# A graph network on one core: records by ScalarE's queue, five slots for rows, weights and masks, two waits in place of four

## What was changed

The records and the edge features are loaded from ScalarE's queue, three groups ahead, after the exponential of a group; the destination logits are loaded by SyncE beside the rows, and counted with them. Rows, keys, masks and weights have five slots (one for each group of a round) in place of three. TensorE waits before an adjacency window for two counters in place of four, and ScalarE evacuates the counts ahead of the weights. The window keys are worked out from the window's node in place of a table of their own, and small lists move in memory to make room.

```diff
-KEY = 512
+KEY = 510
+KPN = KEY // WN
...
-        rows_sl = new(P, GS, WG, CH, XC)
+        rows_sl = new(P, NG, WG, CH, XC)
...
-        ckey = new(P, GS, WG * CH)
+        ckey = new(P, NG, WG * CH)
...
-        coh = new(P, GS, WG * CH, WN)
+        coh = new(P, NG, WG * CH, WN)
...
-        grh = new(P, GS, WG * CH, WH)
+        grh = new(P, NG, WG * CH, WH)
...  win_sync
                 for g in range(NG):
-                    wait_reg(sp, rec_used[g], b + layer * B)
-                    if g in ADJ[layer]:
-                        wait_reg(sp, adj_used[g], b)
-                    offs = offsets_sync(b, g)
-                    for w in range(WG):
-                        sp.dma_start(rec_sl[:, g, w, :], edge_rows(rec_d, offs[w])).then_inc(rec_loaded[g], 16)
-                        if g in ADJ[layer]:
-                            sp.dma_start(ef_sl[:, built_before(layer, g), w, :], edge_rows(a["edge_features"], offs[w])).then_inc(adj_loaded[g], 16)
-                    sp.dma_start(er_sl[:, g, :], er_d[...]).then_inc(rec_loaded[g], 16)
                     blocks = sp.value_load(need_row[...], min_val=1, max_val=NBLK)
                     wait_reg(sp, s("msg_ready"), blocks + layer * NBLK)
-                    done = b * NG + (NGR * layer + former_group(g) + 1)
+                    done = b * NG + (NGR * layer + g - NG + 1)
                     if not (isinstance(done, int) and done <= 0):
                         wait_reg(sp, s("win_psum"), done)
+                    sp.dma_start(er_sl[:, g, :], er_d[...]).then_inc(rows_loaded[g], 16)
...  win_vector, keys
-            v.tensor_tensor(ckey[...], r[:, :, :, 0], bc(wk, 2, CH), ALU.subtract)
+            v.scalar_tensor_tensor(ckey[...], bc(wn, 2, CH), -float(KPN), r[:, :, :, 0], ALU.mult, ALU.add)
...
-                        wait_some(d, s("adj_psum"), windows_before(layer, b, built_through(layer, former_group(x)) * WG))
+                        if x in ADJ[layer]:
+                            wait_some(d, s("adj_psum"), windows_before(layer, b, built_through(layer, x) * WG - cycle(layer)))
...  win_tensor
                 pe.wait_ge(s("adj_evacuated"), windows_before(layer, b, max(0, n - 2)))
-                pe.wait_ge(s("cnt_evacuated"), windows_before(layer, b, max(0, n - 2)))
-                pe.wait_ge(s("onehot_made"), windows_before(layer, b, n + 1))
                 pe.wait_ge(s("rows_weighted"), windows_before(layer, b, n + 1))
...  win_scalar
+                act_(stage_c[...], cb[...], ACT.Copy).then_inc(s("cnt_evacuated"), 1)
                 act_(stage_w[...], wb[...], ACT.Copy, scale=1.0 / LOW).then_inc(s("hi_evacuated"), 1)
-                act_(stage_c[...], cb[...], ACT.Copy).then_inc(s("cnt_evacuated"), 1)
...
+            def records(b, x):
+                wait_reg(act, rec_used[x], b + layer * B)
+                if x in ADJ[layer]:
+                    wait_reg(act, adj_used[x], b)
+                offs = offsets(mybir.EngineType.Activation, b, x)
+                for w in range(WG):
+                    act.dma_start(rec_sl[:, x, w, :], edge_rows(rec_d, offs[w])).then_inc(rec_loaded[x], 16)
+                    if x in ADJ[layer]:
+                        act.dma_start(ef_sl[:, built_before(layer, x), w, :], edge_rows(a["edge_features"], offs[w])).then_inc(adj_loaded[x], 16)
...
+            for x in range(AHEAD):          # AHEAD = 3
+                records(0, x)
...
                     act.wait_ge(s("logits_made"), b * NG + (ng + g + 1))
-                    wait_some(act, s("win_psum"), b * NG + (ng + former_group(g) + 1))
-                    act_(flat(grh[:, g % GS]), flat(gd[:, g % GS]), ACT.Exp).then_inc(s("exp_made"), 1)
+                    wait_some(act, s("win_psum"), b * NG + (ng + g - NG + 1))
+                    act_(flat(grh[:, g]), flat(gd[:, g % GS]), ACT.Exp).then_inc(s("exp_made"), 1)
                     act.dma_start(max_d[...], top_b[...]).then_inc(top_stored[g % 2], 16)
+                    if g + AHEAD < NG:
+                        records(b, g + AHEAD)
+                    elif not (isinstance(b, int) and b == B - 1):
+                        records(b + 1, g + AHEAD - NG)
                     for n in todo[1:-1]:
                         evacuate(b, n)
```

More of the change, by code:

```diff
@@ L136, in build @@
         seg_t = new(EF, N)
+        nover, cum, offv = (at(seg_off + i * 640, NT, NW) for i in range(3))
+        lists = arena[2 * F // 2:2 * F // 2 + 1, seg_off + 1920:seg_off + 1920 + 6 * 640 + 2 * NBLK].bitcast(I32)
+        ptr_row = lists[:, 0:NW + 1]
+        items = lists[:, 640:640 + 4 * NW]
+        need_row = lists[:, 5 * 640:5 * 640 + NW]
+        pace_row = lists[:, 6 * 640:6 * 640 + 2 * NBLK].rearrange("p (l j) -> p l j", j=NBLK)
         small_off = top[0]
         win_node = new(P, NW)
[L139 to L142, removed]
         fixed = top[0]
@@ L150, in build @@
         idx_cur = new(P, RING, BK).bitcast(I32)
-        need_row = new(1, NW).bitcast(I32)
-        pace_row = new(1, 2, NBLK).bitcast(I32)
         er_sb = new(NT, T, H)
@@ L224, in build @@
         assert top[0] <= oh_top, (top[0], oh_top)
-        nover, cum, offv = (at(items_off + i * 640, NT, NW) for i in range(3))
         xT_sb = at(seg_off, F, N)
@@ L263, in build @@
         segb = new(EF, BN)
-        assert top[0] <= fixed, (top[0], fixed)
-        top[0] = fixed
+        top[0] = max(top[0], fixed)
         per_node = new(NT, T, QC)
@@ L312, in build @@
             "ga_stored gat_psum gat_y gat_tanh gat_h gat_hT gat_hTc gat_v gat_xt "
-            "gat_done conv_w we_made pn_copied pn_psum pn_evac out_stored ln_var ln_std passed_sp passed_pool "
+            "gat_done conv_w we_made pn_copied pn_psum pn_evac out_stored ln_var ln_std passed_sp passed_pool passed_act "
             "ov_cleared ov_zeroed ex_loaded ex_psum ex_done cnt_evacuated low_free top_x top_xt top_xb x_hl x_low cv_self cv_psum cv_aggc cv_y cv_ev cv_yT cv_yTc cv_f cv_done bn_sum bn_mean bn_var bn_std "
@@ L320, in build @@
         msg_stored = [sem(f"msg_stored{i}") for i in range(RING)]
-        rows_loaded = [sem(f"rows_loaded{i}") for i in range(GS)]
+        rows_loaded = [sem(f"rows_loaded{i}") for i in range(NG)]
         top_stored = [sem(f"top_stored{i}") for i in range(2)]
@@ L351, in wait_reg @@
             eng.wait_ge(semaphore, value)
-            eng.sem_inc(s(f"passed_{'sp' if eng is nc.sync else 'pool'}"), 1)
+            eng.sem_inc(s(f"passed_{'sp' if eng is nc.sync else 'act' if eng is nc.scalar else 'pool'}"), 1)
         def rounds(eng, count, peel=True):
@@ L359, in rounds, with rounds_to_last @@
                 yield i
+        def rounds_to_last(eng, count):
+            yield 0
+            with eng.Fori(1, count - 1) as i:
+                yield i
+            yield count - 1
         def range_from_one(eng, count):
@@ L446, in table_sync, with offsets @@
             sp.dma_start(table_rows(), xt).then_inc(s("table_stored"), 16)
-        def offsets_sync(b, g):
+        def offsets(engine, b, g):
             return nc.values_load_multi_w_load_instructions(
-                ptr_row[0:1, bass.ds(b * (NG * WG) + g * WG, WG)], engines=(mybir.EngineType.SP,), min_val=0, max_val=EP - CAP,
+                ptr_row[0:1, bass.ds(b * (NG * WG) + g * WG, WG)], engines=(engine,), min_val=0, max_val=EP - CAP,
                 skip_runtime_bounds_check_because="a start is a count of edges of at most E = 200000, and E + CAP is below EP")[1]
@@ L458, in win_sync @@
                 for g in range(NG):
-                    wait_reg(sp, rec_used[g], b + layer * B)
-                    if g in ADJ[layer]:
-                        wait_reg(sp, adj_used[g], b)
-                    offs = offsets_sync(b, g)
-                    for w in range(WG):
-                        sp.dma_start(rec_sl[:, g, w, :], edge_rows(rec_d, offs[w])).then_inc(rec_loaded[g], 16)
-                        if g in ADJ[layer]:
-                            sp.dma_start(ef_sl[:, built_before(layer, g), w, :], edge_rows(a["edge_features"], offs[w])).then_inc(adj_loaded[g], 16)
-                    sp.dma_start(er_sl[:, g, :], er_d[bass.ds(b * BN + g * GN, GN), :].rearrange("n h -> (n h)").unsqueeze(0).to_broadcast([P, GN * H])).then_inc(rec_loaded[g], 16)
                     blocks = sp.value_load(need_row[0:1, bass.ds(b * (NG * WG) + g * WG + WG - 1, 1)], min_val=1, max_val=NBLK)
                     wait_reg(sp, s("msg_ready"), blocks + layer * NBLK)
-                    done = b * NG + (NGR * layer + former_group(g) + 1)
+                    done = b * NG + (NGR * layer + g - NG + 1)
                     if not (isinstance(done, int) and done <= 0):
                         wait_reg(sp, s("win_psum"), done)
-                    offs = offsets_sync(b, g)
+                    sp.dma_start(er_sl[:, g, :], er_d[bass.ds(b * BN + g * GN, GN), :].rearrange("n h -> (n h)").unsqueeze(0).to_broadcast([P, GN * H])).then_inc(rows_loaded[g], 16)
+                    offs = offsets(mybir.EngineType.SP, b, g)
```

(49 more changed lines are left out.)

## The program it belongs to

```python
def _gat_conv(x, src, dst, W, al, ar, b, act):          # twice, H = 4 heads, F = 64
    z = (x @ W).reshape(N, H, F)
    el = jnp.sum(z * al, axis=-1);  er = jnp.sum(z * ar, axis=-1)
    e = jax.nn.leaky_relu(el[src] + er[dst], 0.2)
    m = jax.ops.segment_max(e, dst, num_segments=N)
    ex = jnp.exp(e - m[dst])
    s = jax.ops.segment_sum(ex, dst, num_segments=N)
    alpha = ex / s[dst]
    return act(jax.ops.segment_sum(z[src] * alpha[..., None], dst, num_segments=N) + b)
...
# three weighted convolutions, one plain segment sum, two convolutions with edge features:
# sums over the same edges, out[dst] += weight * h[src]
```

## The kernel as it stood

| what | before |
|---|---|
| time, median of 3 (lowest to highest) | 7016.41 us (7012.7 to 7026.37) |
| the profiled execution: time, span | 7009.46 us, 7007.8 us |
| VectorE busy from 250 to 1,000 us | 610.14 of 750 us |
| ScalarE busy from 250 to 1,000 us | 397.08 of 750 us |
| VectorE idle before the keys (L963), whole span | 623.0 us, mostly ended by the load of the destination logits |
| ScalarE idle before the exponential (L1826), whole span | 695.9 us, ended by VectorE's logits (L1086) |
| ScalarE idle before L1826, L1787, L1766, from 250 to 2,600 us | 411.4, 406.7, 169.8 us |
| GpSimd's gathers (L742), both stages | 3,136, mean 996 ns |

### Profiler output for the unedited kernel

The page is one execution under the profiler, slowest core; times in us unless marked ns, Lnnn a source line. Parts: engine busy times, 40 slices in busy tenths (PEclk is TensorE's granted clock), DMA queues, the critical chain, the costliest instruction groups (busy, mean ns, idle before and its releaser), DMA issues.

```text
span 7007.8 us, 122909 instructions
## 1 busy us (share of the span) xinstructions
PE 4226.2 (60%) x31053; PEld 2838.5 (41%) x31053; DVE 4034.8 (58%) x12374; ACT 2114.3 (30%) x5890; POOL 3311.6 (47%) x3550
## 2 busy tenths in 40 slices
PE   1565666665666653544544445445599788868764
PEld 1233333333333451222222222224577676657654
DVE  4788888887888644766776777666611111021344
ACT  0455555555555312333333333333000000000000
POOL 2777777777777207777777777773000000000000
PEclk9777777777777656666666666666599999989987
DMA  5566666666666314555555555554299999989875
GB/s 92 143 168 167 165 167 168 167 168 164 168 168 168 113 30 108 139 142 142 147 140 142 144 141 144 142 139 122 83 415 417 368 416 374 416 334 409 364 322 232
DMA packets 942896, 1428.95 MB, mean 204 GB/s; under 512 B 484452, under 2 KB 690362, under 8 KB 926337
## 3 DMA queue, kind: packets, MB, share of 16 engines
q1 hardware_dynamic: 696416, 950.83, 40.3%
q0 software_dynamic: 128976, 222.12, 14.3%
q10 hardware_dynamic: 117260, 253.43, 9.8%
HBM read 1052.56 MB, written 373.27 MB: 203 GB/s over the span
## 4 chain that ended last, share of the span: by engine, by line
DVE 32%; DMA 18%; PE 13%; issue 13%; DVEq 9%; SPq 9%; POOL 5%; POOLq 0%; ACT 0%; ACTq 0%
DMA arena<-adj_w_d 9%; DVE arena L956 6%; POOL arena L742 5%; DMA arena<-adj_c_d 4%; DVEq L970 3%; DVE arena L979 3%; DVE arena L957 3%; PE bank L1632 3%; PE bank L1636 3%; PE bank L1633 3%; DMA arena<-er_d 2%; SPq L450 2%; DVE arena L986 2%; DVE arena L1042 2%; DVE arena L1084 2%
## 5 line engine op out<-in xcount | busy, mean ns | idle before, releaser
L742 POOL DMA_INDIRECT arena<-table_d,arena x3136 | 3124.4, 996 | 1074.9 <-issue 820.7
L1493 PE MATMUL bank<-arena 128*128 128x500 f16 x3750 | 1264.5, 490 | 1449.6 <-DVE arena L1042 1268.6
L1766 ACT ACTIVATE arena<-arena 128x128 f16<-128x128 f16 x3750 | 1133.5, 388 | 772.5 <-DVEq L1051 760.5
L1493 PEld LDWEIGHTS bank<-arena 128*128 128x128 f16 x3750 | 417.5, 119 | 2066.8 <-issue 1862.0
L1632 PE MATMUL bank<-arena 125*128 125x250 f16 x3750 | 856.8, 274 | 155.3 <-DMA arena<-adj_w_d 131.9
L1633 PE MATMUL bank<-arena 125*128 125x250 f16 x3750 | 852.7, 273 | 0.0
L956 DVE TENSOR_SCALAR arena<-arena 128x500 f16<-128x500 f16 x1875 | 688.0, 367 | 139.8 <-issue 126.5
L1514 PE MATMUL bank<-arena 128*65 128x40 f32 x7500 | 530.1, 239 | 259.7 <-ACT arena L1826 259.5
L1787 ACT ACTIVATE arena<-bank 128x500 f16<-128x500 f32 x625 | 361.6, 579 | 1004.5 <-PE bank L1495 966.5
L1514 PEld LDWEIGHTS bank<-arena 128*65 128x65 f32 x7500 | 507.8, 148 | 371.6 <-ACT arena L1826 354.7
L1495 PE MATMUL bank<-arena 128*128 128x500 f16 x1875 | 641.4, 461 | 0.0
(11 more groups left out here) (228 smaller groups left out, 4338.0 us busy)
## 6 DMA issues: line engine op xcount, KB each, us to landing
arena<-adj_w_d SPq DMA_DIRECT2D x750, 625.0 KB, 10.8
arena<-adj_c_d SPq DMA_DIRECT2D x375, 625.0 KB, 12.0
adj_w_d<-arena ACTq DMA_DIRECT2D x125, 1250.0 KB
arena<-msg_d SPq DMA_DIRECT2D x1250, 103.5 KB
msg_d<-arena POOLq DMA_DIRECT2D x196, 552.0 KB
adj_c_d<-arena ACTq DMA_DIRECT2D x125, 625.0 KB
arena<-table_d,arena POOLq DMA_INDIRECT x3136
arena<-in_edge_features SPq DMA_DIRECT2D x625, 51.0 KB
```

The lines of the kernel that those rows point to most:

```text
L742: g_.indirect_dma_start(ring[:, i, k * XC:(k + 1) * XC], None, table_d, bass.IndirectOffsetOnAxis(ap=idx_cur[:, i, k:k + 1], axis=0)).then ...
L1493: mm(wb, lhsT=row_oh[:, slot, c, i, :], rhs=col_oh[:, slot, c, :], start=(c == 0 and i == 0), stop=(c == CH - 1 and i == 1))
L1766: last = act_(row_oh[:, slot, c, i, :], row_oh[:, slot, c, 2, :], ACT.Copy, scale=rec[:, c * REC + 2 + i:c * REC + 3 + i])
```

## Timing with the edit

The edit cost 3.3% of the run time.

The changed kernel takes 7253.59 us (median of 8 runs, 7246.7 to 7262.58), the kernel before 7019.07 us in the same runs: a ratio of 1.0334, 95% interval 1.0323 to 1.0345. It is slower by 234.5 us. The profiled execution spans 7252.0 us.

The account below looks back on a forecast made before the run. The prediction took GpSimd's gathers to bound both window stages, so only the tails behind them, about 15 and 10 us, would shrink: 7,016 - 25 = 6,991 us, with a range of 6,955 to 7,035 us.

Parts of the forecast that it names:

- GpSimd's gathers bound both stages, at 1.40 us apiece, whatever the other engines do: Both window stages: 1,568 gathers each at 1.40 us, about 2,190 us a stage, left as they are by the change.
- ScalarE has about 8 us of slack in a group, against some 7 us of loads: First stage, three groups of five: ten loads at 0.52 us plus offsets, between the exponential and an evacuation, fit ScalarE's slack.
- the strongest way to lose: First stage: ScalarE's loads hold VectorE above the gathers' pace by 0.5 us in 125 groups, 60 us; slower given 0.16.
- The extra slots and the two dropped TensorE waits lie off the path: Extra slots and two dropped TensorE waits: off the path, with no time given to them in the sum.
- The tails behind the last gather shrink by 15 and 10 us: Ends of both stages: SyncE's 51.1 and 39.0 us waits for the last aggregate shrink by about 15 and 10 us.
- VectorE's wait for the loads ahead of the keys, which was to vanish: Both window stages: VectorE's 623 us wait for records mostly vanishes, as they no longer stand behind row loads.

## Review

### Why the prediction was wrong

The main cause: the change has ScalarE issue the record and feature loads between a group's exponential and an evacuation that VectorE needs for the next group. In three groups of five, offsets and ten loads hold ScalarE's queue for about 7 us there. That closes a loop through ScalarE and VectorE of 19.7 us in these groups, and in one of the three the turn of ScalarE's program loop comes on top. Over the first stage a group takes 19.8 us, where 17.6 us was the pace; the stage ends 245 us later, and the kernel is 234.5 us slower. With the loads put back on SyncE, all else as changed, the kernel took 6990.8 us; with this part alone in the kernel before it took 7210.6 us, 198.6 us more than before.

**"GpSimd's gathers bound both stages, at 1.40 us apiece, whatever the other engines do."** Right for the second stage as far as the rate shows: 717 gathers in 1,000 us before and after. Wrong for the first. GpSimd waits there for counts of VectorE's steps, and the short waits before (under 1 us each) meant only that VectorE kept up, barely: both went at 17.6 us a group. Once VectorE was late, the gathers fell from 356 to 316 in 500 us. With the loads on SyncE they rose to 363, so 1.40 us was not their own limit even before. The chain of waits had shown it: between 500 and 2,000 us of the kernel before VectorE's lines have its largest shares (14.2% the one-hots of line 956), and the gathers are not among the first ten; between 3,000 and 4,000 us the gathers have the largest share of any line, 10.4%. An engine that looks like the bound, but waits for counters of another, is only as steady as that other.

**"ScalarE has about 8 us of slack in a group, against some 7 us of loads."** This is the step that failed. The danger was named, at the right place in the program, with the right 7 us, but priced at 0.5 us a group and 60 us in all, and so even the strongest way to lose, 7,075 us, lies far under the measured 7253.6 us. It measured 2.0 to 2.2 us a group (245 us over 124 intervals of the stage; 19.82 less 17.61 us between 500 and 2,000 us). The slack is the sum over three places, 411, 407 and 170 us in front of three lines, and the loads stand in only one. What had to be added up was the loop: exponential and loads to the next evacuation 7.4 us, evacuation 1.2, weighing 5.3, evacuation 1.0, then VectorE's low part, maxima and subtraction and the hand-over, 4.8; together 19.7 us. Without the 6.7 us that the evacuation stood behind the loads, the same loop is about 13 us, by estimate. Over a round the intervals come to 16.8, 19.5, 19.8, 16.5 and 26.5 us, 99.1 us in place of 88.0; the 26.5 us hold the turn of ScalarE's loop, some 6 us, which lay off the chain before and which the prediction didn't have. With the same loads ahead of the wait for the logits, where ScalarE stands idle while VectorE makes the maxima, the kernel took 7004.5 us, no different from before: ScalarE could carry the work, not at that place.

The Trainium skill, "PSUM — Partial Sum Buffer", section "Engine vs sequencer instructions", says that the queues of ScalarE and VectorE are strictly first in, first out. The trace agrees: TensorE's window was finished by about 1,510 us, and its evacuation began at 1518.71 us, 0.05 us after the last load was issued. The Trainium skill's "DMA: Bandwidth & Descriptors", section "Issuing engines are not separate DMA queues", says that issuing from several engines saves only the sequencer's time, usually small beside the transfer. How long one of these transfers takes by itself no run here shows; the sequencer's time, 0.5 us a load, was moved to a queue that was needed more than the one relieved.

**"The extra slots and the two dropped TensorE waits lie off the path."** The runs agree for the first stage: with the loads back on SyncE and all of this kept, it has the old pace, 17.60 us. Behind the second stage something of the change may cost: from that stage's last exponential to the end of the span the four profiled kernels with five slots took 2,154 to 2,159 us, the two with three slots 2,148 us. That is one profile each, and no run says which part it is. The order of evacuation that came with the waits was not priced at all. In the longer loop it costs: with weights first again (and the wait on counts with it) the kernel took 7200.3 us, some 43 to 53 us less than as changed. With the loads elsewhere its cost doesn't show, but it wasn't tried alone there.

**"The tails behind the last gather shrink by 15 and 10 us."** Half right, and hidden by the rest. In the second stage the last exponential began 44.9 us after the last gather before (4859.5 less 4814.6) and 30.8 us in the changed kernel (5094.8 less 5064.0): 14 us won, where the records no longer stand behind the rows. VectorE's wait for the loads ahead of the keys, which was to vanish, fell from 453.4 to 76.9 us over both stages, but its wait for the rows rose from 14.7 to 247.8 us. In the first stage, seen where the loads went back to SyncE, the tail didn't shrink but grew, from 53.8 to 70.6 us, while the gathers ended 24 us earlier: VectorE is the slower of the two there. That kernel's 6990.8 us is close to the 6,991 us forecast, but that is in part luck: it is 17.6 us under the kernel before in the same runs, not 25, and of the 20 us by which its second stage ends earlier in the trace, 10 us stand already when that stage's gathers begin, though the first tail grew.

### What to carry to other kernels

Before work goes to an engine with idle time, add up the loop that passes through the place where it goes, engine by engine, from one group to the next and over the turn of the program loop; the engine's idle time summed over all places says nothing of that place. An issued load is work for the queue of the engine that issues it, here 0.5 us each, and everything behind it in that queue waits, evacuations too. If it must be there, put it directly in front of a wait that the engine would spend idle anyway: the same loads cost 234.5 us on one side of such a wait and nothing that could be measured on the other.

### What the runs showed of the hardware

- Loading five offsets into registers took ScalarE's queue 1,294 ns, and SyncE's 1,067 ns, in the changed kernel at about 1,500 us; with the waits ahead of it, 1.8 us passed between the store of the maxima and the first load.
- Once in a round of five groups, where an engine's loop turns, ScalarE stood still for 4.1 to 6.7 us ahead of the weighing and VectorE for 3.5 to 4.4 us ahead of the keys (six turns of the changed kernel between 1,000 and 1,600 us), with nothing named that they waited for. In the turn shown, the interval between exponentials was 26.6 us beside others of 16.8 to 19.7 us, and VectorE had made the first one-hots by about 1,554 us:

```profile
1555.73 0.36 ACTq L1799 DMA_DIRECT2D adj_w_d<-arena  x1
1562.25 5.36 ACT L1762 ACTIVATE arena<-arena 128x128 f16<-128x128 f16 x18 [6.16 <-issue]
```

- The DMA queue that the profile calls "instruction" moved 101 packets between 1,000 and 2,000 us of the changed kernel and 101 to 112 in the other three kernels with the loads on ScalarE; it moved 56 before and 56 with the loads on SyncE. Whether ScalarE's longer turn has to do with them isn't shown, and what the turn costs by itself wasn't tried.
